# Softmax of an attention block: two sequences per step from scores to transposed probabilities, values in batches one slot behind

**Profile.** How to read it: one execution, slowest core, us unless ns; L and a number is a source line. 1 busy time by engine, 2 the same in 40 slices (tenths; PEclk the granted TensorE clock), 3 DMA queues, 4 the chain that set the end, 5 groups by cost and what they waited for, 6 DMA issues and landing times.

```text
span 334.7 us, 6984 instructions
## 1 busy us (share of the span) xinstructions
PE 305.4 (91%) x2124; PEld 272.2 (81%) x2124; DVE 235.5 (70%) x688; ACT 144.2 (43%) x407; POOL 164.6 (49%) x204
## 2 busy tenths in 40 slices
PE   0699699989999999999999999999999986987994
PEld 0566588878899899989998998898989885875994
DVE  2448769667578776877677867876788578785454
ACT  4128623555444535363437353625362634343010
POOL 1006957668744574556554664466356644642000
PEclk9999799999999999999999999999999999998799
DMA  7892011012102131302130212031101110110001
GB/s 265 288 382 54 10 41 65 5 47 49 66 5 77 21 90 39 79 7 74 63 79 4 77 63 72 8 79 64 47 2 48 65 14 33 41 64 34 0 33 63
DMA packets 34712, 21.91 MB, mean 65 GB/s; under 512 B 22658, under 2 KB 28930, under 8 KB 34306
## 3 DMA queue, kind: packets, MB, share of 16 engines
q1 hardware_dynamic: 32722, 15.07, 16.4%
q10 hardware_dynamic: 1968, 6.57, 5.3%
HBM read 16.39 MB, written 5.24 MB: 65 GB/s over the span
## 4 chain that ended last, share of the span: by engine, by line
PE 82%; DVE 7%; ACT 3%; POOL 3%; issue 2%; SPq 1%; DMA 1%; DVEq 0%; ACTq 0%
PE b_out L839 32%; PE b_qkv L839 22%; PE b_s L839 6%; PE b_o L908 5%; PE b_mix L847 4%; PE b_pt L895 4%; PE b_qkv L872 2%; PE b_out L965 2%; PE b_out L963 2%; PE b_out L976 2%; ACT Kbd_hi L434 1%; POOL att L324 1%; DMA wbd<-wcond_dram 1%; DVE w2b_lo L568 1%; DVE att L611 1%
## 5 line engine op out<-in xcount | busy, mean ns | idle before, releaser
L324 POOL TENSOR_TENSOR att<-att,rowmax 128x256 f32<-128x256 f32 x64 | 39.4, 616 | 43.6 <-DVE rowmax L614 43.3
L329 POOL TENSOR_TENSOR att<-att,rowinv 128x256 f32<-128x256 f32 x64 | 39.5, 617 | 37.5 <-DVE rowinv L620 37.4
L839 PE MATMUL b_out<-fw_hi,wfull_hi 128*128 128x324 f32 x224 | 56.7, 326 | 0.0
L447 ACT ACTIVATE att<-att 128x256 f32<-128x256 f32 x64 | 27.1, 423 | 66.0 <-POOL att L324 65.9
L839 PE MATMUL b_qkv<-wqkv_hi,hT_hi 128*128 128x512 f32 (+1 forms) x128 | 46.4, 362 | 1.4 <-DVE hT_lo L568 1.4
L342 POOL TENSOR_TENSOR Kbd_lo<-kT_lo,const 128x512 fp32r<-128x512 f32 x32 | 33.7, 1055 | 26.3 <-DVE kT_lo L568 26.3
L611 DVE TENSOR_TENSOR att<-b_s,const 128x256 f32<-128x256 f32 x64 | 26.8, 418 | 27.6 <-PE b_s L839 27.5
L839 PE MATMUL b_qkv<-wqkv_lo,hT_hi 128*128 128x512 f32 (+1 forms) x128 | 44.0, 344 | 0.0
L839 PE MATMUL b_qkv<-wqkv_hi,hT_lo 128*128 128x512 f32 (+1 forms) x128 | 43.8, 343 | 0.0
L839 PEld LDWEIGHTS b_out<-fw_hi,wfull_hi 128*128 128x128 f32 x224 | 39.5, 193 | 1.9 <-issue 1.2
L443 ACT COPY wo_raw<-b_pt 128x256 f32<-128x256 f32 x64 | 24.5, 382 | 31.0 <-PE b_pt L895 30.3
(11 more groups left out here) (144 smaller groups left out, 752.1 us busy)
## 6 DMA issues: line engine op xcount, KB each, us to landing
xt<-x_dram SPq DMA_DIRECT2D x16, 256.0 KB, 2.7
wfull<-xT_dram SPq DMA_DIRECT2D x8, 512.0 KB, 3.3
out_dram<-afbf_sb SPq DMA_DIRECT2D x16, 256.0 KB, 2.1
wqkv_raw<-wqkv_dram ACTq DMA_DIRECT2D x4, 384.0 KB, 5.2
wqkv_raw<-w2b_dram ACTq DMA_DIRECT2D x1, 1280.0 KB, 9.1
wbd<-wcond_dram SPq DMA_DIRECT2D x64, 4.0 KB, 1.5
afbf_sb<-afbf_dram ACTq DMA_DIRECT2D x1, 1024.0 KB, 4.8
wfull<-wf_dram ACTq DMA_DIRECT2D x1, 1024.0 KB, 5.5
```

The source lines that it names most:

```text
L324: nc.gpsimd.tensor_tensor(att[:, s % 4], att[:, s % 4], m, ALU.subtract).then_inc(sm["shifted"], 1)
L329: nc.gpsimd.tensor_tensor(att[:, s % 4], att[:, s % 4], r, ALU.mult).then_inc(sm["normed"], 1)
L447: nc.scalar.activation(att[:, s % 4], att[:, s % 4], ACT.Exp, scale=float(HD) ** -0.5).then_inc(sm["expd"], 1)
L839: last = nc.tensor.matmul(dst, a, b, start=(first and c == 0 and n == 0), stop=(final and c == len(chunks) - 1 and n == 2))
```

**Old kernel.**

| | before |
|---|---|
| median of 3 runs | 336.4 us |
| profiled execution | 336.47 us, span 334.7 us, granted TensorE clock 0.984 of full speed |
| TensorE matmul (PE) busy | 305.4 us, 91% |
| VectorE (DVE) busy | 235.5 us, 70% |
| ScalarE (ACT) busy | 144.2 us, 43% |
| GpSimd (POOL) busy | 164.6 us, 49% |
| subtraction of the maximum, L324 POOL, 128x256, x64 | mean 616 ns |
| multiplication by the reciprocal, L329 POOL, 128x256, x64 | mean 617 ns |
| mask, L611 DVE, 128x256, x64 | mean 418 ns |
| maximum, L614 DVE, 128x256, x64 | mean 420 ns |
| sum, L618 DVE, 128x256, x16 of the window 155 to 225 us | mean 411 ns |
| exponential, L447 ACT, 128x256, x64 | mean 423 ns |
| low part of the output, L568 DVE oT_lo, 128x512, x4 of that window | mean 680 ns |
| sum of the rotary terms, L333 POOL, 128x640, x14 | mean 1561 ns |
| all waits of PE for other engines | 25.4 us, of them 9.8 for the first load of `wbd` |

**Reference program.**

```python
x = x + attention(mix(x))            # mix: one 32x32 matrix per sequence, chosen by a token id
# attention: 32 query heads, 8 key/value heads of 16, rotary embedding, causal mask
scores = einsum('bhqd,bhkd->bhqk', qr, kr) / 4 + mask
attn   = softmax(scores, axis=-1)
out    = einsum('bhqk,bhkd->bhqd', attn, v) @ Wo.T
x = x + ffn(cond2(x))
# cond2: x @ W.T + 2 * (top-2 of 8 experts, rank 16, softmax gates); ffn: a linear layer with adapters and bias
```

**Change tried.** The loop of the softmax runs over four duos of sequences in a pass and no longer over eight sequences. Mask, maximum, subtraction, exponential, sum, reciprocal and multiplication each take both sequences in one instruction of 128x512 elements, and the copy of the transposes takes 128x512 too; TensorE makes six score matmuls in one even slot and four transposes three slots later. `att` keeps its size, as two buffers of two sequences. The values of a duo stand in the slot of its transposes, behind other matmuls of that slot. The places in the lists of VectorE, GpSimd, ScalarE and TensorE move as the diff shows.

```diff
@@ -34,7 +34,8 @@
 TILES = NSEQ // SEQ_PER_TILE
 PAIRS = TILES // 2
 SLOTS = 2 * SEQ_PER_TILE
-BATCH = 2
+DUO = 2
+DUOS = SLOTS // DUO
 HKV, REP, HD = 8, 4, 16
 C = D // P
 QKV = D + 2 * HKV * HD
@@ -127,10 +128,10 @@
         Vbd = sb("Vbd", [P, 2, SEQ_PER_TILE, 2, 64])
         v_dram = nc.dram_tensor("v_scratch", [2, P, P], F32).ap()
 
-        att = sb("att", [P, 4, HKV, S])
-        rowmax = sb("rowmax", [P, 2, HKV])
-        rowsum = sb("rowsum", [P, 2, HKV])
-        rowinv = sb("rowinv", [P, 2, HKV])
+        att = sb("att", [P, 2, DUO * HKV, S])
+        rowmax = sb("rowmax", [P, 2, DUO * HKV])
+        rowsum = sb("rowsum", [P, 2, DUO * HKV])
+        rowinv = sb("rowinv", [P, 2, DUO * HKV])
         PTs = wo_raw[:, :, :].rearrange("p c (x h n) -> p (c x) h n", x=2, h=2)
         oT_hi, oT_lo = pair_of("oT", [P, REP, 2, SEQ_PER_TILE, S])
...
-            def shift(i, s):
-                pool.wait_ge(sm["maxed"], 8 * i + s + 1)
-                m = rowmax[:, s % 2, :].unsqueeze(2).broadcast_to([P, HKV, S])
-                nc.gpsimd.tensor_tensor(att[:, s % 4], att[:, s % 4], m, ALU.subtract).then_inc(sm["shifted"], 1)
-
-            def normalise(i, s):
-                pool.wait_ge(sm["inverted"], 8 * i + s + 1)
-                r = rowinv[:, s % 2, :].unsqueeze(2).broadcast_to([P, HKV, S])
-                nc.gpsimd.tensor_tensor(att[:, s % 4], att[:, s % 4], r, ALU.mult).then_inc(sm["normed"], 1)
+            def shift(i, u):
+                pool.wait_ge(sm["maxed"], DUOS * i + u + 1)
+                m = rowmax[:, u % 2, :].unsqueeze(2).broadcast_to([P, DUO * HKV, S])
+                nc.gpsimd.tensor_tensor(att[:, u % 2], att[:, u % 2], m, ALU.subtract).then_inc(sm["shifted"], 1)
+
+            def normalise(i, u):
+                pool.wait_ge(sm["inverted"], DUOS * i + u + 1)
+                r = rowinv[:, u % 2, :].unsqueeze(2).broadcast_to([P, DUO * HKV, S])
+                nc.gpsimd.tensor_tensor(att[:, u % 2], att[:, u % 2], r, ALU.mult).then_inc(sm["normed"], 1)
 
...
@@ -358,16 +359,14 @@
             def body(i, k):
                 for s in range(SLOTS):
 
-                    if s == 0 and pair(k - 1):
-                        normalise(i - 1, SLOTS - 1)
-                    if s == 6 and pair(k):
-                        normalise(i, s - 1)
+                    if s == 7 and pair(k):
+                        normalise(i, s // DUO)
                     if s == 7 and k >= 0 and pair(k + 1):
                         rope_sum(i + 1, 1)
-                    if pair(k):
-                        shift(i, s)
-                    if s not in (0, 6) and pair(k):
-                        normalise(i, s - 1)
+                    if s % DUO == 0 and pair(k):
+                        shift(i, s // DUO)
+                    if s in (1, 3, 5) and pair(k):
+                        normalise(i, s // DUO)
                     if s in (0, 1) and pair(k):
                         k_blocks_low(i, 1, s)
                     if s in (5, 6) and pair(k + 1):
...
-            def probs_T_copy(i, k, s):
-                act.wait_ge(sm["pT"], 8 * i + s + 1)
-                if k == 0 and s == 0:
+            def probs_T_copy(i, k, u):
+                act.wait_ge(sm["pT"], DUOS * i + u + 1)
+                if k == 0 and u == 0:
                     act.wait_ge(sm["wo_l"], C)
                 if k > 0:
-                    act.wait_ge(sm["pv"], 8 * (i - 1) + s + 1)
-                nc.scalar.copy(PTs[:, s].rearrange("p h n -> p (h n)"), b_pt[:, 0:2 * P]).then_inc(sm["pT_sb"], 1)
-
-            def exps(i, s):
-                act.wait_ge(sm["shifted"], 8 * i + s + 1)
-                nc.scalar.activation(att[:, s % 4], att[:, s % 4], ACT.Exp,
+                    act.wait_ge(sm["pv"], 8 * (i - 1) + DUO * u + DUO)
+                nc.scalar.copy(PTs[:, DUO * u:DUO * u + DUO].rearrange("p b h n -> p (b h n)"),
+                               b_pt[:, :]).then_inc(sm["pT_sb"], 1)
+
+            def exps(i, u):
+                act.wait_ge(sm["shifted"], DUOS * i + u + 1)
+                nc.scalar.activation(att[:, u % 2], att[:, u % 2], ACT.Exp,
                                      scale=float(HD) ** -0.5).then_inc(sm["expd"], 1)
 
...
@@ -481,11 +480,10 @@
                         o_high(i, 0)
                     if s == 6 and pair(k - 1) and k < PAIRS - 1:
                         gh_high(i - 1, k - 1, 0)
-                    if s < 2:
-                        if pair(k - 1):
-                            probs_T_copy(i - 1, k - 1, SLOTS - 2 + s)
-                    elif pair(k):
-                        probs_T_copy(i, k, s - 2)
+                    if s == 1 and pair(k - 1):
+                        probs_T_copy(i - 1, k - 1, DUOS - 1)
+                    if s in (3, 5, 7) and pair(k):
+                        probs_T_copy(i, k, s // DUO - 1)
...
@@ -504,8 +502,8 @@
                         exps(i, 0)
                     if s == 1 and pair(k - 1):
                         o_high(i - 1, 1)
-                    if pair(k) and s > 0:
-                        exps(i, s)
+                    if s in (2, 4, 6) and pair(k):
+                        exps(i, s // DUO)
                     if s == 1 and pair(k + 1):
                         value_copy(i + 1, k + 1, 0)
...
-            def mask_and_max(i, k, s):
-                dve.wait_ge(sm["scored"], 8 * i + s + 1)
-                m = mask.unsqueeze(1).broadcast_to([P, HKV, S])
-                nc.vector.tensor_tensor(att[:, s % 4], b_s[:, 0:HKV * S].rearrange("p (g k) -> p g k", g=HKV), m,
+            def mask_and_max(i, u):
+                dve.wait_ge(sm["scored"], DUOS * i + u + 1)
+                m = mask.unsqueeze(1).broadcast_to([P, DUO * HKV, S])
+                nc.vector.tensor_tensor(att[:, u % 2], b_s[:, :].rearrange("p (g k) -> p g k", k=S), m,
                                         ALU.add).then_inc(sm["masked"], 1)
-                dve.wait_ge(sm["masked"], 8 * i + s + 1)
-                nc.vector.tensor_reduce(rowmax[:, s % 2, :], att[:, s % 4], AX.X, ALU.max).then_inc(sm["maxed"], 1)
-
-            def row_sums(i, s):
-                dve.wait_ge(sm["expd"], 8 * i + s + 1)
-                nc.vector.tensor_reduce(rowsum[:, s % 2, :], att[:, s % 4], AX.X, ALU.add).then_inc(sm["summed"], 1)
-                dve.wait_ge(sm["summed"], 8 * i + s + 1)
-                nc.vector.reciprocal(rowinv[:, s % 2, :], rowsum[:, s % 2, :]).then_inc(sm["inverted"], 1)
+                dve.wait_ge(sm["masked"], DUOS * i + u + 1)
+                nc.vector.tensor_reduce(rowmax[:, u % 2, :], att[:, u % 2], AX.X, ALU.max).then_inc(sm["maxed"], 1)
+
+            def row_sums(i, u):
+                dve.wait_ge(sm["expd"], DUOS * i + u + 1)
+                nc.vector.tensor_reduce(rowsum[:, u % 2, :], att[:, u % 2], AX.X, ALU.add).then_inc(sm["summed"], 1)
+                dve.wait_ge(sm["summed"], DUOS * i + u + 1)
+                nc.vector.reciprocal(rowinv[:, u % 2, :], rowsum[:, u % 2, :]).then_inc(sm["inverted"], 1)
 
...
@@ -726,22 +723,18 @@
                         finish(i - 1, k - 1, 0)
                     if s == 7 and pair(k + 1):
                         rope_products(i + 1, k + 1, 1)
-                    if s == 0 and pair(k - 1):
-                        row_sums(i - 1, SLOTS - 1)
                     if s == 0 and k > 0 and pair(k + 1):
                         mix_low(i + 1, 1)
                     if s == 1 and pair(k - 2):
                         gh_low(i - 2, k - 2, 1)
-                    if s == 6 and pair(k):
-                        row_sums(i, s - 1)
-                    if pair(k):
-                        mask_and_max(i, k, s)
+                    if s % DUO == 0 and pair(k):
+                        mask_and_max(i, s // DUO)
                     if s == 0 and pair(k):
                         k_low(i, 1)
                     if (k, s) == (0, 0):
                         mix_low(1, 1)
-                    if s not in (0, 6) and pair(k):
-                        row_sums(i, s - 1)
+                    if s % DUO == 1 and pair(k):
+                        row_sums(i, s // DUO)
                     if s == 1 and pair(k - 1):
                         o_low(i - 1, 1)
...
-            def scores(i, k, s):
-                t, b = s // SEQ_PER_TILE, s % SEQ_PER_TILE
-                if b == 0:
+            def scores(i, k, u):
+                t = u * DUO // SEQ_PER_TILE
+                if u % 2 == 0:
                     pe.wait_ge(sm["kbd_l"], 2 * (2 * i + t + 1))
                     pe.wait_ge(sm["qT_l"], 2 * i + t + 1)
-                if k > 0 or s > 0:
-                    pe.wait_ge(sm["masked"], 8 * i + s)
-                keys = slice(S * b, S * b + S)
-                split_product(b_s[:, 0:HKV * S], [(QT_hi[:, t, b].rearrange("p r s -> p (r s)"),
-                                                   QT_lo[:, t, b].rearrange("p r s -> p (r s)"),
-                                                   Kbd_hi[:, t, :, keys], Kbd_lo[:, t, :, keys])]
```

(90 more changed lines are left out.)

**Outcome.** The edit cost 5.6% of the run time.

The changed kernel takes 356.0 us (median of 4 runs, 354.6 to 357.5) against 337.3 us of the kernel before in the same comparisons: 1.056 times as long, with a 95% interval of 1.048 to 1.064. The profiled execution has a span of 355.3 us, 20.6 us more than the 334.7 us of the kernel before.

What follows compares the result with a forecast made beforehand. The prediction took TensorE to bound the kernel, so what counts is whether its next operand comes in time. It summed 336.4 + 13.5 of losses - 3.5 - 2 of gains = 344.4 us and predicted 344, 8 in 10 between 337.5 and 349.5.

Steps and rivals of the forecast that it cites:

- two gains, 5.5 us together: TensorE: fewer switches between transposes and products, booked at 3.5 us, and shorter softmax waits in the last pass, booked at 2.
- The rotary sum comes 2.2 us later against 0.94 us of slack, 9 us in all: Slot 7, GpSimd multiplies duo 3 before the rotary sum: about 1.3 us in each of five passes, 2 in the seventh.
- The gates stand behind longer mask and maximum, 0.6 us in six passes: Slot 6, VectorE: mask and maximum, both longer by 0.27 us, delay the gates' low part before the expert matmuls; 3.5 us.
- The buffer of the result in slot 7 adds 1 us: Slot 7: the wait for the store buffer adds about 1 us.
- Fewer changes between transposes and products give 2 to 5 us: TensorE: three or four fewer switches per pass save 0.3 to 0.6 us, 2 to 5 us over eight passes.
- Half of the 3.8 us of waits in the last pass go: Last pass: TensorE waits about 3.8 us for softmax results, and half of it may go.
- The late rotary sum costs the first pass 0 to 1 us, and nothing else is charged there: First pass: the rotary transposes, delayed by GpSimd's multiplication in slot 7, cost 0 to 1 us.
- 9 + 3.5 + 1 for the waits: Forecast losses: 9 us late rotary sum in slot 7, 3.5 late gates in slot 6, 1 store buffer in slot 7.

**Why the prediction was wrong, though its main mechanism was right.**

The prediction said 344 us, within 337.5 to 349.5; the kernel took 356.0. The direction was right; the added time was 18.7 us where 7.6 were forecast. The steps that failed are two gains, 5.5 us together, of which nothing reached the time, and the first pass, which was given 0 to 1 us and cost 4.2.

**Main cause.** TensorE, busy for almost the whole of a middle pass, is made to wait because its operands stand behind other work in the in-order lists of the other engines. The largest single part is GpSimd's list in slot 7, where the sum of the rotary terms stands behind the multiplication of the last duo of the pass, which needs a reciprocal that VectorE computes only after the rotary products. With that one order put back the kernel took 348.0 us instead of 356.0. The same order put into the kernel before, with single sequences, took it from 337.1 to 346.7 us. With this put back, the low part of the gates and the addition of the result moved ahead on VectorE, and the copies of the third duo moved ahead on ScalarE, the kernel with duos took 341.0 us and its middle pass 34.68 us, where the kernel before needs 34.70. The longer steps have a part in it all the same: on VectorE the low part of the gates stood behind mask and maximum before the change as well, and it came too late only when these took 0.69 us each instead of 0.42 and began after six score matmuls instead of three. This is read from the two timelines; no run separates it.

The Trainium skill, in "TensorE: Matmul & The Clock Gate", the table of the engine at its start, has the queues of ScalarE, VectorE and GpSimd as strictly first in, first out, while TensorE may pull weight loads ahead. The trace agrees for GpSimd: it stood idle for 2.46 us ahead of the multiplication, with both operands of the rotary sum ready for about 1 us of that.

Point by point:

- *The rotary sum comes 2.2 us later against 0.94 us of slack, 9 us in all.* Right in the mechanism, a little high in size. The sum ended 3.5 us behind its operands instead of 1.6, so 1.9 us later; the multiplication took 1.05 us and not 1.2. The wait was 0.83 to 0.85 us in each of five passes and 2.80 us in the seventh. With the order put back the five passes were 5.8 us shorter, the seventh 1.9, and the kernel 8.0 in all.
- *The gates stand behind longer mask and maximum, 0.6 us in six passes.* The wait was 0.70 us in five passes and 1.59 in the seventh. As a separate cost it was too simple: with the gates alone moved ahead the wait went to the next matmuls, 0.69 us for the addition of the result, and a pass became only 0.2 us shorter. Several operands are late by nearly the same amount, and the wait shows under whichever comes last.
- *The buffer of the result in slot 7 adds 1 us.* No wait for a store is in the trace. The first fused matmul, which waits for the addition of the result into that buffer, started 0.28 us behind the last transpose where it was 0.14 before, which makes 0.8 us over six passes, an estimate from one pass.
- *Fewer changes between transposes and products give 2 to 5 us.* Wrong. With the waits removed the middle pass takes 34.68 us against 34.70, so no gain can be measured. The longer interval of a first product behind transposes is real, 0.08 to 0.11 us more than the usual one in the start times of a middle pass, where a fused or expert matmul follows them. But 16 transposes start 0.11 us apart in either grouping, the value matmuls form four groups of eight in both kernels, and all first intervals behind a change of the kind of work are longer than usual by 1.0 us in sum before and 0.9 us with the lists put right.
- *Half of the 3.8 us of waits in the last pass go.* Half right, and the sum came out with the wrong sign. The waits for multiplied or copied probabilities in the last pass and tail fell from 4.2 to 2.7 us, but those for the expert gates rose from 2.5 to 4.6, and the stretch takes 57.7 us instead of 56.3. There TensorE has too little other work to cover the chain of a duo: the mask and the maximum take 0.68 and 0.69 us, the subtraction 1.05, the exponential 0.63, and VectorE's next item is the sum, so it idles 1.2 to 1.8 us in the middle of each chain, while the residual and the gates stand behind that sum. TensorE waits 2.54 us for the last-but-one gates where it was 0.91 before. That this is the reason was read from the timeline; no run reordered it.
- *The late rotary sum costs the first pass 0 to 1 us, and nothing else is charged there.* The largest miss among the passes: 4.2 us, none of it from the rotary sum. From slot 3 to slot 7 that pass took 17.8 us before and 21.9 after, and still 21.9 with the rotary sum put back. There are no fused layers of an earlier pair yet, so the value matmuls stand directly behind the transposes of their duo, and ScalarE's copy of these stands behind the exponential of the next duo. TensorE waits 1.32 and 2.92 us. With the copy of the third duo put ahead of that exponential the second wait was 0.87 us and the stretch 3.6 us shorter. In the middle passes 12 us or more lie between the scores and the transposes of a duo.
- *The clock.* Not in the sum at all. Behind the 2.92 us wait the granted clock was 0.57 over 4 us, between the two levels of 1.2 and 2.4 GHz. Of the 3.6 us given back only 2.1 were the wait itself. The other 1.5 us are put down to the clock: 4 us at 0.57 hold 1.7 us less work than at full clock, an estimate.

The sum of the stretches holds together. The profiled executions differ by 20.6 us, of which 2.5 lie ahead of slot 3 of the first pass, where executions differ whatever the edit. Of the other 18.1 us, 9.6 lie in five middle passes, 4.2 in the first, 2.9 in the seventh and 1.3 at the end. Of these 7.5 (five passes and the seventh by 5.8 and 1.9, the end by -0.2) go with the rotary order. The forecast had 9 + 3.5 + 1 for the waits, close to the 12.5 us of the six passes, and that closeness is partly luck: the two further orders on VectorE gave back 1.9 us there, and 2.3 us went with the copies on ScalarE, which were not in the forecast. It missed by the two gains that did not come, 5.5 us together, by the first pass, and by 1.3 us at the end.

What stays open: the last 4 us between 341.0 and 337.1 us. In the profiled executions the seventh pass has 0.8 us of them, the last pass and tail 0.8, the first pass 0.6, and the rest lies ahead of slot 3 of the first pass, where executions differ by up to 2.8 us whatever the edit.

**What to carry to other kernels.**

When steps are merged on engines with fixed lists, check for every instruction that feeds the bound engine what now stands ahead of it in its own list, and what that one waits for; a merged step is long, and its wait is longer than its work. Do it for the first and the last pass separately, where little other work covers a chain, and don't book a gain for engines that were not the bound. Moving one late operand forward may only show the next one, so the lists are put right together and judged by the length of a pass.

**What the runs showed of the hardware that was not expected.**

- A multiplication or subtraction on GpSimd with one operand spread over the inner dimension took 617 ns for 128x256 and 1050 ns for 128x512, not twice as much; the forecast had 1.2 us. A plain subtraction of 128x512 on the same engine took about 1.3 us.
- Waits of 0.70 and 0.84 us in a middle pass left the granted clock at 1.00; behind waits of 2.8 and 2.9 us it fell to 0.58 and 0.57 over 4 us. The Trainium skill, "TensorE: Matmul & The Clock Gate", part 1, has two states of the engine's clock, 1.2 and 2.4 GHz. The trace agrees: 2 us behind the 2.8 us wait show 0.50 (300 to 302 us), and the 2 us that follow the low stretch behind the 2.9 us wait show 1.00 (77 to 79 us).
